# Counting over a ring of six PSUM banks, with TensorE waiting for freed banks itself

## The edit

The ring has six banks in place of four; the small coefficient matmuls move from bank 4 to bank 6. GpSimd's pass_free, its table and the semaphore slots_ok are gone. A turn of TensorE now begins with a load of four words; each word belongs to a group of three or two pairs and holds the bank numbers of the group, three bits each, and above them the count that slots_free must have reached. TensorE takes the count out with two register operations and waits on slots_free itself, once a group, and for the group's one-hots at the same place. The bank number is the window modulo six, which VectorE works out with a multiplication and a shift while it makes the tables. ScalarE's loop over groups of eight windows is unrolled by three, since the banks repeat after three groups.

```diff
--- before.py
+++ after.py
@@ -65,6 +65,11 @@
 TURNS = S // U
 HALF = S // 2
 RING = 4
+CRING = 6
+COEF_BANK = 6
+SIXTH, SIXTH_SHIFT = 10923, 16
+GROUPS = ((0, 3), (3, 5), (5, 8), (8, 10))
+FREE_SHIFT, FREE_MASK = 9, 0xFF
 FAR = 4095
 FIELDS = 5
 CCH = 8
@@ -74,7 +79,7 @@
 PARTS = 3
 HALVES = 3
 HU = U // 2
-BANK_BITS = 2
+BANK_BITS = 3
 GRING = 64
 GSTEP = 4
 BATCH = 5
@@ -89,7 +94,9 @@
 BASE = 10
 MASK = (1 << BASE) - 1
 BLOCK = 256
-assert max(S, NW + RING, NT) <= MASK and NW % RING == 0 and RING == 4
+assert max(S, NW, NT) <= MASK and NW % RING == 0 and RING == 4
+assert all(w * SIXTH >> SIXTH_SHIFT == w // CRING for w in range(NW)) and CRING <= 1 << BANK_BITS
+assert NW + CRING <= FREE_MASK
 AT = 320
 OUT_PARTS = tuple((max(g - 4, 3), g) for g in range(NG, 3, -4)) + ((0, 3),)
 SLOT = 256
@@ -169,6 +176,7 @@
         stage = sb("stage", [P, WPG, LO], BF16)
         keys = sb("keys", [P, 2 * S], F32)
         keyP, loP = keys[:, 0:S], keys[:, S:2 * S]
+        tab_count = sb("tab_count", [1, TURNS, len(GROUPS)], I32)
         dlP = sb("dlP", [P, S], F32)
         src_col = sb("src_col", [P, NT], I32)
         iota16 = sb("iota16", [P, LO], I16)
@@ -187,9 +195,6 @@
 
 
 
-
-        tab_bank = sb("tab_bank", [1, TURNS], I32)
-        tab_free = sb("tab_free", [1, S // 2], U16)
 
         tab_sum = sb("tab_sum", [1, TURNS, 2], I32)
         tab_pair = sb("tab_pair", [1, TURNS], I32)
@@ -257,6 +262,8 @@
         ts_s = carve(S // 2).bitcast(I16)
         ws_s = carve(S // 2).bitcast(I16)
         bank_s = carve(S // 2).bitcast(I16)
+        sixth_i = carve(S).bitcast(I32)
+        words = carve(TURNS * len(GROUPS))
         tidx_i = carve(TC).bitcast(I32)
         tidx = carve(TC)
         wf_i = carve(TC).bitcast(I32)
@@ -268,7 +275,7 @@
         grpM = carve(NG * (TURNS + 1)).rearrange("p (g n) -> p g n", g=NG)
         grp_f = carve(TURNS + 1)
         moves = carve(S)
-        bits = carve(2 * TURNS).rearrange("p (k c) -> p k c", k=2)
+        bits = carve(TURNS)
         moved = carve(2 * S).rearrange("p (k s) -> p k s", k=2)
         turn_f = carve(TURNS + 1)
         x_sb = carve(NG * FEAT).rearrange("p (g f) -> p g f", g=NG)
@@ -327,7 +334,6 @@
         setup_over = sem("setup_over")
 
         slots_free = sem("slots_free")
-        slots_ok = sem("slots_ok")
         oh_ready = sem("oh_ready")
         pairs_done = sem("pairs_done")
         staged = sem("staged")
@@ -503,7 +509,7 @@
             pool.memset(ones_bf[:], 1.0).then_inc(pool_c, 1)
             pool.memset(zeros[:], 0.0).then_inc(pool_c, 1)
             for u in range(U):
-                pool.memset(weights[:, 0, u:u + 1], float(1 << BANK_BITS * u)).then_inc(pool_c, 1)
+                pool.memset(weights[:, 0, u:u + 1], float(1 << BANK_BITS * (u % HU % 3))).then_inc(pool_c, 1)
                 pool.memset(weights[:, 1, u:u + 1], float(1 << BASE + u - 1) if u else 0.0).then_inc(pool_c, 1)
 
             def load_types(c, b):
@@ -522,35 +528,18 @@
                 span = slice(at, at + CCH * BASES) if isinstance(c, int) else ds(at, CCH * BASES)
                 pool.dma_start(coef_dram[:, span], coef_out[:, b]).then_inc(coef_st[b], 16)
 
-            free_regs = [pool.alloc_register(f"free{i}") for i in range(HU)]
-
-            def pass_free(c):
-
-                first = c * HU
-                pool.load(free_regs, tab_free[0:1, slice(first, first + HU) if isinstance(c, int) else ds(first, HU)])
-                for reg in free_regs:
-                    pool.wait_ge(slots_free, pool.snap(reg, min_val=1, max_val=NW + RING - 1))
-                    pool.sem_inc(slots_ok, 1)
-
             pool.wait_ge(types_st, 16)
             for c in range(HALVES):
                 load_types(c, c)
-            pool.wait_ge(tables_in, 4)
-            pass_free(0)
-            pass_free(1)
             reload_types(HALVES, 0)
             assert (CT_TURNS - 1 - HALVES) % HALVES == 0
             pool.addr_align(BLOCK, offset=0, max_nops=0)
             with pool.Fori(0, (CT_TURNS - 1 - HALVES) // HALVES) as q:
                 for j in range(HALVES):
-                    pass_free(q * HALVES + (j + 2))
                     reload_types(q * HALVES + (j + 1 + HALVES), (j + 1) % HALVES)
                     store_coefs(q * HALVES + j, j)
             for c in range(CT_TURNS - HALVES, CT_TURNS + 1):
-                pass_free(c + 1)
                 store_coefs(c - 1, (c - 1) % HALVES)
-            with pool.Fori(CT_TURNS + 2, TURNS) as c:
-                pass_free(c)
 
 
             pool.wait_ge(prop_done, 1)
@@ -675,16 +664,24 @@
             dve.wait_ge(pool_c, PC0 + 2 * U)
             step(dve.memset(moves[0:1, 0:1], 0.0), False)
             step(dve.tensor_tensor(moves[0:1, 1:S], ws_s[0:1, 1:S], ws_s[0:1, 0:S - 1], ALU.subtract))
-            step(dve.tensor_single_scalar(bank_s[0:1, :], ws_s[0:1, :], RING - 1, ALU.bitwise_and))
+            step(dve.tensor_scalar(sixth_i[0:1, :], ws_s[0:1, :], float(SIXTH), None, ALU.mult))
+            step(dve.tensor_single_scalar(sixth_i[0:1, :], sixth_i[0:1, :], SIXTH_SHIFT, ALU.arith_shift_right))
+            step(dve.scalar_tensor_tensor(bank_s[0:1, :], sixth_i[0:1, :], float(-CRING), ws_s[0:1, :], ALU.mult, ALU.add))
             for k, row in enumerate((bank_s, moves)):
                 step(dve.tensor_tensor(turn(moved[:, k]), turn(row), weights[:, k].unsqueeze(1).broadcast_to([1, TURNS, U]),
                                        ALU.mult), k == 1)
-            step(dve.tensor_reduce(bits[0:1], moved[0:1].rearrange("p k (c u) -> p k c u", u=U), AX.X, ALU.add))
-            step(dve.tensor_copy(tab_bank[:], bits[0:1, 0]), False)
-            step(dve.tensor_single_scalar(tab_free[:], ws_s[0:1, :].rearrange("p (n k) -> p n k", k=2)[:, :, 1], float(RING),
-                                          ALU.add), False)
-            step(dve.scalar_tensor_tensor(tab_sum[:, :, 0], turn_at(ws_s, U - 1), -1.0, bits[0:1, 1], ALU.mult, ALU.add), False)
-            step(dve.scalar_tensor_tensor(tab_pair[:], turn_at(ts_s, U - 1), 1.0, bits[0:1, 1], ALU.mult, ALU.add))
+            halves_of = lambda row: row[0:1, :].rearrange("p (n k) -> p n k", k=HU)
+            word_of = lambda i: words[0:1, :].rearrange("p (n i) -> p n i", i=2)[:, :, i]
+            for i, (lo, hi) in enumerate(GROUPS[0:2]):
+                step(dve.tensor_reduce(word_of(i), halves_of(moved[:, 0])[:, :, lo:hi], AX.X, ALU.add), i == 1)
+            for i, (lo, hi) in enumerate(GROUPS[0:2]):
+                step(dve.scalar_tensor_tensor(word_of(i), halves_of(ws_s)[:, :, hi - 1], float(1 << FREE_SHIFT), word_of(i),
+                                              ALU.mult, ALU.add), i == 1)
+            step(dve.tensor_single_scalar(tab_count[:].rearrange("p c i -> p (c i)"), words[0:1, :],
+                                          float(CRING << FREE_SHIFT), ALU.add), False)
+            step(dve.tensor_reduce(bits[0:1, :], turn(moved[:, 1]), AX.X, ALU.add))
+            step(dve.scalar_tensor_tensor(tab_sum[:, :, 0], turn_at(ws_s, U - 1), -1.0, bits[0:1, :], ALU.mult, ALU.add), False)
+            step(dve.scalar_tensor_tensor(tab_pair[:], turn_at(ts_s, U - 1), 1.0, bits[0:1, :], ALU.mult, ALU.add))
             step(dve.tensor_single_scalar(tab_sum[:, :, 0], tab_sum[:, :, 0], float(NW), ALU.add), False)
             step(dve.tensor_scalar(tab_pair[:], tab_pair[:], -1.0, float(NT + ((1 << U - 1) - 1 << BASE)), ALU.mult, ALU.add), False)
             step(dve.tensor_single_scalar(tab_end[:], pair_of(1), 1.0, ALU.add), False)
@@ -727,7 +724,7 @@
                 dve.wait_ge(coef_mm, c + 1)
                 if not (isinstance(c, int) and c == 0):
                     dve.wait_ge(coef_cp, c)
-                dve.tensor_reduce(coef_sum[:], ps[:, 4, 0:CCH * BASES * PARTS].rearrange("p (n k) -> p n k", k=PARTS),
+                dve.tensor_reduce(coef_sum[:], ps[:, COEF_BANK, 0:CCH * BASES * PARTS].rearrange("p (n k) -> p n k", k=PARTS),
                                   AX.X, ALU.add).then_inc(coef_read, 1)
 
             def finish_coefs(c, b, stored):
@@ -961,8 +958,8 @@
 
             pe.wait_ge(setup_over, 1)
             zb, zw = zeros[:, 0:P // 2].bitcast(BF16), zeros[:, 0:256].bitcast(BF16)
-            for r in range(RING):
-                pe.matmul(ps[:, r, :], zb, zw, start=True, stop=True).then_inc(slots_free, 1 if r < RING - 1 else RING)
+            for r in range(CRING):
+                pe.matmul(ps[:, r, :], zb, zw, start=True, stop=True).then_inc(slots_free, 1 if r < CRING - 1 else CRING)
 
             numbers = itertools.count()
 
@@ -972,21 +969,27 @@
             def bank_of(word, place):
 
                 bits = fresh("bank")
-                top = RING - 1 << BANK_BITS * place
-                pe.reg_alu(bits, word, top, ALU.bitwise_and)
+                top = CRING - 1 << BANK_BITS * place
+                pe.reg_alu(bits, word, (1 << BANK_BITS) - 1 << BANK_BITS * place, ALU.bitwise_and)
```

(50 more changed lines are left out.)

## The computation

```python
# block 1: row = src, col = dst
deg = segment_sum(ones, row, N)
edge_weight = dis[row] * dis[col]              # dis = deg ** -0.5
for _ in range(3):
    cur = segment_sum(cur[col] * edge_weight[:, None], row, N)
    acc = acc + cur
x = x + (acc / 4) @ W_out + b_out
# block 2: an edge of type r has W_rel[r] = sum_b w_comp[r, b] * weight[b]
x = x + relu(segment_sum((h @ W_rel)[src, etype] * norm, dst, N) + h_bias + h @ loop_weight)
```

## Where the time went without the edit

| | us |
|---|---|
| time, median of 3 | 1097.66 (1097.58 to 1099.15) |
| span of the profiled execution | 1095.7 |
| that execution's TensorE busy | 854.5 (78%) |
| VectorE busy | 778.7 (71%) |
| ScalarE busy | 358.1 (33%) |
| GpSimd busy | 466.4 (43%) |
| counting matmuls L989, first to last start | 52.5 to 375.5 |

### Its profile

How to read it: one execution, slowest core, us unless ns; L and a number is a source line. 1 busy time by engine, 2 the same in 40 slices (tenths; PEclk the granted TensorE clock), 3 DMA queues, 4 the chain that set the end, 5 groups by cost and what they waited for, 6 DMA issues and landing times.

```text
span 1095.7 us, 27742 instructions
## 1 busy us (share of the span) xinstructions
PE 854.5 (78%) x5568; PEld 597.2 (55%) x5569; DVE 778.7 (71%) x2431; ACT 358.1 (33%) x706; POOL 466.4 (43%) x533
## 2 busy tenths in 40 slices
PE   4766776665667689999934988898888888888766
PEld 3622222222234479999923666666666666566445
DVE  6889999987766264454444777777777878888654
ACT  0413455565666500000223444444343332221100
POOL 2022222212100000001127777777777777777773
PEclk9688777665565589999966999999999999999868
DMA  3012333443433200001276111111111111112112
GB/s 110 1 45 79 91 100 103 111 112 102 111 83 79 77 1 2 1 2 31 83 232 182 48 50 48 49 49 50 50 49 50 51 50 50 50 51 53 50 51 86
DMA packets 64849, 73.25 MB, mean 67 GB/s; under 512 B 12804, under 2 KB 53179, under 8 KB 64667
## 3 DMA queue, kind: packets, MB, share of 16 engines
q1 hardware_dynamic: 48362, 37.30, 12.2%
q0 software_dynamic: 16432, 35.29, 11.9%
HBM read 43.85 MB, written 8.22 MB: 48 GB/s over the span
## 4 chain that ended last, share of the span: by engine, by line
PE 35%; DVE 18%; issue 15%; POOL 9%; DVEq 8%; DMA 7%; ACT 5%; POOLq 2%; SPq 1%; ACTq 0%
PE ps L1070 13%; PE ps L1138 10%; POOL CT L574 8%; PE ps L989 7%; DMA CT<-h_dram,src_col 5%; DVE CT L876 4%; DVE ohbuf L757 3%; PE ps L1118 2%; ACT stage L1218 2%; DVEq L879 2%; DVE CT L879 2%; ACT ps L1220 2%; DVEq L115 2%; DVE ohbuf L754 2%; POOLq L530 2%
## 5 line engine op out<-in xcount | busy, mean ns | idle before, releaser
L574 POOL DMA_INDIRECT CT<-h_dram,src_col x391 | 394.1, 1008 | 125.2 <-issue 96.3
L1138 PE MATMUL ps<-CT 128*128 128x256 f32 x1180 | 315.9, 418 | 72.0 <-DVE CT L879 44.1
L1138 PEld LDWEIGHTS ps<-CT 128*128 128x128 f32 x1180 | 211.2, 198 | 171.0 <-issue 151.3
L879 DVE SCALAR_TENSOR_TENSOR CT<-iota,dlP,CT 128x256 f32<-128x256 int16 x590 | 286.5, 486 | 5.6
L876 DVE COPY CT<-CT 128x128 f32 x590 | 137.6, 233 | 139.7 <-PE ps L1138 66.5
L989 PE MATMUL ps<-ohbuf 128*128 128x400 bf16 x395 | 143.7, 463 | 63.2 <-POOLq L533 36.8
L1277 ACT COPY CT<-ps 128x256 f32<-128x256 f32 x200 | 77.8, 389 | 328.0 <-PE ps L1138 324.1
L1218 ACT CAST stage<-ps 128x800 bf16<-128x800 f32 x100 | 82.5, 825 | 158.8 <-PE ps L989 157.6
L512 POOL DMA_DIRECT2D u<-types_dram x49 | 31.7, 651 | 230.5 <-ACT ps L1220 103.4
L989 PEld LDWEIGHTS ps<-ohbuf 128*128 128x128 bf16 x395 | 41.5, 105 | 149.6 <-issue 134.2
L1070 PE MATMUL ps<-u,CT 128*128 128x192 bf16 x1250 | 108.0, 249 | 6.3 <-DVEq L807 6.3
(11 more groups left out here) (170 smaller groups left out, 643.7 us busy)
## 6 DMA issues: line engine op xcount, KB each, us to landing
CT<-stage SPq DMA_DIRECT2D x200, 100.0 KB, 3.0
u<-types_dram POOLq DMA_DIRECT2D x49, 128.0 KB, 2.9
CT<-h_dram,src_col POOLq DMA_INDIRECT x391, 2.6
coef_dram<-coef_out POOLq DMA_DIRECT2D x49, 64.0 KB, 2.5
CT<-coef_dram SPq DMA_DIRECT2D x1, 3048.0 KB, 13.3
out<-CT SPq DMA_DIRECT2D x4, 256.0 KB
ohbuf<-x SPq DMA_DIRECT2D x3, 320.0 KB, 3.8
x_dram<-ohbuf SPq DMA_DIRECT2D x3, 320.0 KB, 3.0
```

The source lines that it names most:

```text
L574: pool.indirect_dma_start(out=gring[:, (j + 1) % GRING, :], out_offset=None, in_=h2_dram, in_offset=bass.IndirectOffsetOnAxis(ap=src_col[: ...
L879: dve.scalar_tensor_tensor(kpair[:, u, :, :], iota_w, dl, coef_flat[:, ds(tiles * -BASES + NT * BASES, BASES)].unsqueeze(2) .broadcast_to( ...
L1138: pe.matmul(ps[:, ds(summed.place(counts[u][0], RING), 1), 0:WIN * BASES], gpair[:, u, :], kpair[:, u, :, :].rearrange("p b d -> p (b d)") ...
```

## Forecast, written ahead of the run

Counting was taken as paced by VectorE up to 200 us, its 18 us of idle time bounding the middle stretch's gain. Terms of -14, -5 and +2 us summed to -17 us, giving 1080 us, range 1067 to 1092.

## Timing with the edit

Faster: a run takes 3.3% less time than it did.

The kernel with the change took 1061.12 us (median; 1060.07 to 1063.11) beside 1097.79 us for the kernel before on the same chip: a ratio of 0.9667, with a 95% interval from 0.9652 to 0.9681, so 36.7 us less.

A forecast was written before the change was run, and what follows sets the result against it.

The forecast's parts named there:

- the 17 us of the forecast: Whole kernel: 14 us off from 200 to 315 us, 5 us off after, 2 us on for table making.
- VectorE sets the pace up to 200 us, and its idle time after that is what can come back: Counting: nothing to win up to 200 us; from 200 to 315 us at most 18 us, 14 taken.
- the discount for other engines close behind: Counting, 200 to 315 us: 14 of 18 us taken, since VectorE and ScalarE (69 us busy) then press themselves.
- Five us from the last ten turns, out of TensorE's idle 16: Counting after 315 us: TensorE, 45 of 61 us busy, carries degree sums too; 5 us of its 16 idle come off.
- The added table loads on TensorE, 25 us, mostly hide: Counting, mostly before 315 us: 32 more loads at 0.77 us, 25 us, where TensorE has 43 and 40 us idle.
- The way in which the kernel was to end slower: Up to 315 us: loads and register work make TensorE the pacemaker, giving about 1102 us; slower 0.07.
- Two us for the longer table making: Before counting: two long operations (0.6 us each) and some short ones at 0.18 us add 2 us.
- What follows counting shifts along: After the counting stage: what follows moves along with it, with no gain or cost of its own in the sum.

## Review

### Why the prediction was wrong

The main cause of the 36.7 us is the depth of the ring of PSUM banks, which the forecast named and gave no price of its own. With six banks and GpSimd still passing freed banks on to TensorE, the kernel took 1067.1 us, 31.7 less than before; with four banks and TensorE waiting itself it took 1081.3 us, 17.5 less. The two overlap, as the change with both gains 36.7. That the 17 us of the forecast lie near the 17.5 of the direct wait alone is luck: the forecast was for both parts, and its terms of 14 us off, 5 us off and 2 us on stand against 17.8 off, 1.0 off and 0.8 on in that run.

- **VectorE sets the pace up to 200 us, and its idle time after that is what can come back.** The mechanism was right: with the change VectorE is busy 226.9 of 229.8 us between the first and the last coefficient matmul, in the first 49 turns of counting, and leaving out its comparison of the edge types, 0.26 us of the chain of waits a turn, shortened that stretch by 0.27 us a turn. The term was mis-sized: 14 us were taken out of 18, and 23.4 came. VectorE's idle time over the whole of that stretch was 21.0 us, and fell to 2.9; the part ahead of 200 us had been set to nothing, and the discount for other engines close behind was not needed. The other 5.3 us are less busy time of VectorE inside the stretch, 226.9 us for 232.2, which no run takes apart.
- **Five us from the last ten turns, out of TensorE's idle 16.** This is the step that failed: 17.4 us came. What the deeper ring does there had no price, and TensorE's busy time was taken as a floor. With GpSimd out of the way and four banks these turns took 66.7 us, little less than the 67.7 before; with six banks and GpSimd passing them on they took 56.6, and with both changes 50.3. With four banks, ScalarE's copy and clearing (0.83 and 0.84 us), the pairs that they release and the degree sums stand in one cycle: with the sums moved away 59.1 us were left, and in 58 of them TensorE waited 16.0 us for ScalarE's clearing and ScalarE 14.4 us for TensorE's pairs; with six banks and the sums moved away too the same waits were 4.3 and 3.1 us in 43. TensorE's idle time fell by 12.6 us in these turns and its busy time by 4.8, from 49.8 to 45.1 us for the same work, since the granted clock rose from 0.55 to 0.69: in the kernel with the change a pair matmul took 541 ns at the median in a stretch at 0.50 and 341 in one at 1.00.
- **The added table loads on TensorE, 25 us, mostly hide.** Right: a second load of the words in every turn left the time at 1060.4 us. They are also cheaper than the 0.77 us taken from the kernel before, at 0.333 us for four words. The way in which the kernel was to end slower, TensorE held up by its own loads and register work, did not come about.
- **Two us for the longer table making.** Right in size: the first coefficient matmul started 2.7 us later, and 0.8 to 3.0 us later in the runs that make the same tables.
- **What follows counting shifts along.** Right but for 1.7 us: from the last pair to the first propagation matmul it was 12.6 us after 10.9. Propagation began 36.4 us earlier, and from there to the end of the span it was 708.5 us after 709.3.

Left open: why TensorE's granted clock rose in the last ten turns, between its two levels of 1.2 and 2.4 GHz, and how much of the shorter waits in turn comes from the shorter pairs. Less waiting by itself does not explain the rise: with six banks and the degree sums moved behind counting, TensorE was idle for 13.1 of 46.0 us there, at a clock of 0.75. In the run with six banks and GpSimd passing them on, TensorE's four words were two-byte numbers and their load took 1.138 us for 0.333; so of the last 6.3 us that the change gains over it in these turns, the part of the detour is not separated from that of the load.

### What to carry to other kernels

Where several engines hand buffers round in a ring, a change of depth and a change of the hand-over's latency are two changes: find the cycle through the ring in the chain of waits, and price each of them by stage, because more depth can take out a latency that a shorter hand-over only reduces. Idle time on the engine that would set the pace is the first measure of what can come back, over the whole stretch and not only over the part where it is large; and TensorE's busy time at a low granted clock is no floor for it, since the same matmuls take less when the clock rises. Once one engine works without a gap, look next at what it could hand over, and time the receiver's effect on it, as the comparison of the edge types (12 us lost) and the product of coefficients and norms (6.9 us won) on GpSimd show.

### What the runs showed of the hardware

- A load of registers from a table in SBUF cost GpSimd's queue 0.25 us a word, with five two-byte words (1.257 us) and with fifteen (3.782 us). The engine alone does not set the price: TensorE's queue took 0.333 us for four four-byte words, 1.138 us for four two-byte words, and 0.79 us for three four-byte words in the kernel before (67.6 to 291.6 us). What makes the four four-byte words cheap was not tried, nor such a table on GpSimd.
- GpSimd's work beside VectorE can lengthen VectorE's. With the comparison of 128x512 bf16 elements on GpSimd, VectorE's 400-column one-hots took 378 ns on average for 319; with a product of 128x128 f32 they took 327 for 314. The Trainium skill ("SBUF — State Buffer", section "SBUF: two separate sides") says that these two engines share a port pair, and that a GpSimd instruction, or a VectorE instruction in a two-port mode or (against a GpSimd one that reads SBUF) with two SBUF inputs, holds it for itself until it ends. The longer 400-column one-hots, which read one tile and a scalar, agree with it in direction if they run in such a mode, which no run shows; the 640-column ones, which have two SBUF inputs, did not grow (817 ns for 818) beside the comparison, and no run here shows the lock itself. The Trainium skill's "Perfetto Trace Analysis" (section "Optimizing Scalar/DVE Operations") warns that handing work from one of them to the other might not help; here it lost 12 us for the comparison and gained 6.9 us for the product. What in the two operations makes the difference was not tried.
